# Two more places for expert weights in the last block of tokens, and the LSTM's gate inputs stored part by part

## The chip, the cores and the metric

The kernel runs on all 8 NeuronCores of one Trainium2 chip. Each core runs the same program on its own data, and no core waits for another. The time is that of one execution in microseconds on the device, taken from the slowest core; the number compared is the median of several executions.

## What is computed

Four layers work one after the other on `x` (4 sequences of 512 tokens, 256 wide), each adding its result to `x`. Each has a conditioning part and a mixture of experts. Cut to the core:

```python
x = x + moe_top2_of_8(x + x @ (base + a @ b.T))         # layer 0: a, b from the conditioning vector
h = lstm(x)                                             # layer 1: xp = x @ Wx + b
#   per token: i, f, o, g from xp_t + h @ Wh;  c = f*c + i*g;  h = o*tanh(c)
x = x + h + shared_experts(rms(h)) + top2_of_8(rms(h))  # each expert: gelu(u @ W1 + b1) @ W2 + b2, 256 -> 1024 -> 256
x = x + moe(tanh(x @ W_ih.T + h_term))                  # layer 2: 8 experts of 256 x 256
x = x + gated_moe(adapter(x))                           # layer 3: 8 experts 256 -> 128 -> 256 and a shared one
```

The LSTM is the only part in which a token depends on the token before it; everything behind it works on each token alone.

## The kernel before, in words

Two cores share one of the four sequences. Both run the first stage (layer 0 and the inputs of the LSTM's gates) and the whole LSTM, 512 steps. What follows the LSTM is done in three blocks, by the windows 0 to 230, 230 to 386 and 386 to 512 of the tokens; each core takes half of a window, so 115, 78 and 63 tokens. Products are made in fp32 quality from pairs of fp16 numbers, a high and a low part, three matmuls for one.

The order of the work is written out by hand. `first_plan` and `chunk_plan` give lists of slots; between two steps of the LSTM (`step`) each engine does one slot of other work. During window 0 this is the first stage of tiles 1 to 3 (128 tokens each) and the splitting of all weights into high and low parts, during window 1 it is block 0, during window 2 it is block 1. Block 2 has no LSTM beside it: it runs alone at the end. The engines follow one program order each and wait for one another by counting semaphores.

**The gate inputs.** `xp` makes for each of the eight gate parts and each tile a product of 128 columns (tokens) in one of three PSUM banks (`DP`). ScalarE (L715) writes its fp16 high part to `XP`, then VectorE (L1045) the low part. `XP` has 8192 fp16 numbers in a partition. Before, they lie token by token: the 16 numbers of a token (8 parts, high and low) stand together, so a write of one part for 128 tokens goes to every sixteenth element, 32 bytes apart. In each step TensorE adds the token's numbers to the three PSUM banks of the gates by a matmul with a unit matrix (L1470), 6, 6 and 4 columns, one run of neighbours each. Then come the products with the state `H` (L1457, L1462). VectorE's last instruction of a step is at L942. Tile 0 is special: its first 32 tokens are done ahead of the LSTM, and the other 96 (`xq`) in four steps of tile 1.

**The expert weights.** Ten MLP experts of layer 1 and the experts of layers 2 and 3 make `NEW` = 12 sets for a block. A set has two halves of 1 MB (for the MLPs: `W1`, then `W2`), split once and kept in device memory (`split_weights`). SyncE's queue loads them for each block into `NB` = 6 places (`EW`), in turn: set `e` of block `q` goes to place `(12 q + e) % 6`. For each set the queue first waits until the place is free: the first half by the `up` products of the set that held it, the second by its `down` products (`a_fill`, `d_fill`). TensorE waits for a half at `loaded`, once ahead of the first product of it. In block 2 sets 0 to 5 go to places that block 1 left, and sets 6 to 11 follow as sets 0 to 5 of the same block are used up.

**Resident weights** lie in `WH` and `WL` (high and low), in the order of `RESIDENT`. They are converted unit by unit (`EARLY_UNITS`), the first ones ahead of tile 0 and the others in slots of tile 0 (`LEAD_AT`), by one instruction of ScalarE and one of VectorE each.

Of the kernel before, what the change touches and what calls it, by code (L numbers as in the profile page):

```python
# [18 lines left out]
T = 512  # L19
D = 256  # L20
C = D // P
# [4 lines left out]
NQ = len(WINDOWS)  # L26
NOWN = sum(OWN)
TILES = T // P
# [6 lines left out]
NEW = NE1 + 2  # L35
HW = 2 * H1
# [3 lines left out]

NB, SPLIT_NB = 6, 3

AHEAD = 32
GATES = 4 * D
GC = GATES // P

S = 64.0
# [1 line left out]
LN_EPS = 1e-5  # L49
RMS_EPS = 1.1920928955078125e-07  # L50

RESIDENT = [("Wh_ifo", C * 768), ("Wx_g", C * 256), ("Wh_g", C * 256), ("Wx_ifo", C * 768), ("Wd", C * 512),
            ("Wu", 4 * D), ("wgate", C * E),
            ("ew3", E * D), ("Wih", C * D), ("sw12", C * D), ("sw3", D), ("gatew", C * E), ("egsg", C * (E + 1))]
OFF = {}
_at = 0
for _n, _w in RESIDENT:
# [3 lines left out]
LATE = OFF["ew3"]  # L61


EARLY_UNITS = [(4096, 1024, S), (5120, 1024, S), (6144, LATE - 6144, S), (1536, 512, 2 * S), (2048, 1024, S),
               (1024, 512, S / 2), (3072, 1024, S), (0, 1024, S / 2)]

FIRST_UNITS, LEAD_UNITS = 3, 4

LEAD_AT = {1: 4, 7: 5, 12: 6, 13: 7}
LATE_HI = len(EARLY_UNITS)  # L70
LATE_UNITS = [(a, min(RU, RES_COLS - a), S) for a in range(LATE, RES_COLS, RU)]
NPAIR = 3
# [201 lines left out]
            HI_AT[_part, _stage, _i] = len(HI_AT) + 1  # L274


class Slots:


# [13 lines left out]
def adaln_lstm_moe(nc, a, out, split):  # L293
    with ExitStack() as ctx:
# [3 lines left out]
        def sem(name):  # L298
            return ctx.enter_context(nc.semaphore(name))


        WH, WL = sb("WH", [P, RES_COLS], F16), sb("WL", [P, RES_COLS], F16)
        EW = [[sb(f"EW{h}{i}", [P, 2 * HW], F16) for i in range(NB)] for h in range(2)]
# [24 lines left out]
        IDF, IDH, IDS = sb("IDF", [P, P]), sb("IDH", [P, P], F16), sb("IDS", [P, P], F16)  # L328
# [30 lines left out]
        XP = sb("XP", [P, T * GC * 2], F16)  # L359
# [18 lines left out]
        half_in, half_free = ([sem(f"{n}{i}") for i in range(2)] for n in ("half_in", "half_free"))  # L378
        w_hi, res_lo, e_hi = sem("w_hi"), sem("res_lo"), sem("e_hi")
        split_out = [sem(f"split_out{i}") for i in range(SPLIT_NB)]  # L380
        w_in = [[sem(f"w_in{h}{i}") for i in range(NB)] for h in range(2)]
        s_ln, s_lnp, s_lnT, s_ae, s_hc, s_h, s_hd = (
            sem(n) for n in ("s_ln", "s_lnp", "s_lnT", "s_ae", "s_hc", "s_h", "s_hd"))
        f_fill, f_cols, f_rows, f_bias, dw_fill, dw_sum, dw_hi, dw_lo = (
# [3 lines left out]
        d_fill, d_hi, d_free = sem("d_fill"), sem("d_hi"), sem("d_free")  # L388
# [6 lines left out]
        l_pre, l_sum, l_gate = ([sem(f"{n}{x}") for x in "abo"] for n in ("l_pre", "l_sum", "l_gate"))  # L395
# [21 lines left out]


        def place(q, e):
            return (q * NEW + e) % NB  # L420

        def loads(q, e):
            return (q * NEW + e) // NB + (place(q, e) >= SPLIT_NB)

        def ew(half, q, e, at, n):
            t = EW[half][place(q, e)]
            return t[:, at:at + n], t[:, HW + at:HW + at + n]

        def dwp(which, c, at, n):
            o = (which * C + c) * D + at  # L430
# [3 lines left out]
        def d_at(part, stage, i=0):  # L434
            return D_AT[part, stage, i]
# [42 lines left out]
        def xp_view(part, stage, pos, v):  # L478
            lo, hi = tokens(part, stage)
            at = (part[1] - (stage == "xq")) * P  # L480
            return XP[:, :].rearrange("p (t q) -> p t q", q=2 * GC)[:, at + lo:at + hi, 2 * pos + v]

        @block.sync
        def _(sp):
            sp.dma_start(LNX[:, :], a["cond"]).then_inc(s_cond, 16)
            sp.dma_start(COL[:, :], a["cols"]).then_inc(s_cond, 16)

            def temporary(names, ready):
                for name in names:
                    sp.dma_start(tmp(name, C * D), a["tmpw"][:, TO[name]:TO[name] + C * D]).then_inc(ready, 16)  # L490

            temporary(("w1_0", "w1_3"), s_w1)

            def load(what, i, src, width):
                r, use = ring(what, i)
                if use:

                    sp.wait_ge(raw_free[r], use)
                sp.dma_start(RAW[r][:, 0:width], src).then_inc(raw_in[r], 16)

            def load_row(h):

                if h < 2:
                    sp.wait_ge(raw_free[RS], 1)
                else:
                    sp.wait_ge(half_free[h % 2], h // 2)
                sp.dma_start(HALF[h % 2], a["factors"][FUNITS + h // 2, :, h % 2 * 512:(h % 2 + 1) * 512]).then_inc(half_in[h % 2], 16)

            def store(i):

                n, u = divmod(i, UPS)
                r, use = ring("set", i)
                sp.wait_ge(raw_free[r], use + 1)
                dst, src = (w.rearrange("p (v c) -> p v c", v=2)[:, :, u % 2 * RU:(u % 2 + 1) * RU]
                            for w in (split[SPLIT[n], u // 2], EW[u // 2][n % SPLIT_NB][:, :]))
                sp.dma_start(dst, src).then_inc(split_out[n % SPLIT_NB], 16)

            rows = list(range(2 * (NPAIR - 1) * FUNITS))
            for what, i in RING:
                if what == "factor":  # L520
                    load(what, i, a["factors"][i], RU)
                    if i == FUNITS - 1:
                        sp.dma_start(RXL[0], a["x"][0:P, :]).then_inc(x_first, 16)
                        temporary(("base0",), s_base)
                        for w3 in range(NPAIR):
                            sp.dma_start(FB[w3], a["factor_bias"][:, w3 * 512:(w3 + 1) * 512]).then_inc(s_base, 16)
                        sp.dma_start(RB[:, :], a["rb"]).then_inc(s_rows, 16)
                        sp.dma_start(ROW[:, :], a["rows"]).then_inc(s_rows, 16)
                elif what == "set":
                    n, u = divmod(i, UPS)  # L530
                    load(what, i, a["stream"][SPLIT[n], :, u * RU:(u + 1) * RU], RU)
                    while rows and ROW_EVERY * rows[0] <= NPIECE * i + 1:
                        load_row(rows.pop(0))
                    if i >= RS:
                        store(i - RS)
                else:
                    o, w, _ = (EARLY_UNITS if what == "early" else LATE_UNITS)[i]
                    load(what, i, a["resident"][:, o:o + w], w)
                    if what == "early" and i == len(EARLY_UNITS) - 1:
                        for dst, src in ((B1[:, :], a["b1"]), (GAIN[:, :], a["gain"]), (OWNT[:, :], a["own_t"]),  # L540
                                         (IDXI[:, :], a["idx"])):
                            sp.dma_start(dst, src).then_inc(s_late, 16)
                        temporary(("base_down", "base_upT", "WhhT"), s_late)
                        load_row(rows.pop(0))
                        load_row(rows.pop(0))
            for i in range(NEW * UPS - RS, NEW * UPS):
                store(i)

            for i in range(SPLIT_NB):
                sp.wait_ge(split_out[i], 16 * UPS * (NEW // SPLIT_NB))  # L550
            sp.wait_ge(own_row, NQ)

            def half_set(q, e, half):
                sp.dma_start(EW[half][place(q, e)][:, :], split[e, half]).then_inc(w_in[half][place(q, e)], 16)

            def rows_out(q):
                sp.wait_ge(out_row, q + 1)
                sp.dma_start(out[OWN_AT[q]:OWN_AT[q] + OWN[q], :], RW[q][0:OWN[q], :]).then_inc(st_out, 16)

            for q in range(NQ):  # L560
                for e in range(SPLIT_NB if q == 0 else 0, NEW):

                    q0, e0 = divmod(q * NEW + e - NB, NEW)
                    part = ("chunk", q0)
                    if q0 >= 0 and e0 >= NE1:
                        sp.wait_ge(d_fill, d_at(part, "exp2" if e0 == NE1 else "hid3", E - 1) + 1)
                    elif q0 >= 0:
                        sp.wait_ge(a_fill, a_at(part, "up", (e0 + 1) * UP - 1) + 1)
                    half_set(q, e, 0)
                    if 0 <= e0 < NE1 and q0 >= 0:  # L570
                        sp.wait_ge(d_fill, d_at(part, "down", e0) + 1)
                    half_set(q, e, 1)

                if q:
                    rows_out(q - 1)
            rows_out(NQ - 1)
            sp.wait_ge(st_out, 16 * NQ)
            for half in range(2):
                for i in range(NB):
                    sp.wait_ge(w_in[half][i], 16 * (NQ * NEW // NB - (i < SPLIT_NB)))  # L580

        @block.gpsimd
        def _(g):
# [809 lines left out]
        def _(pe):  # L1393
# [49 lines left out]
            def step(t):  # L1443
                n = t + 1
# [21 lines left out]
                for (bank, at, m), read in zip(GATES3, l_gate):  # L1466
                    if t:
                        pe.wait_ge(read, t)
                    o = t * 2 * GC + 2 * at
                    PE.matmul(bank[:, 0:2 * m], IDH[:, :], XP[:, o:o + 2 * m], start=True, stop=False)  # L1470

                for c in range(C):
                    pe.wait_ge(l_hi[c], n)
# [130 lines left out]
            def chunk(q, slot):  # L1604
# [3 lines left out]
                def loaded(half, e):  # L1608

                    if loads(q, e):  # L1610
                        pe.wait_ge(w_in[half][place(q, e)], 16 * loads(q, e))

                def uT(i, j, last):
                    pe.wait_ge(hs_ready, q + 1)
# [376 lines left out]
```

## Time and profile before

| | us |
|---|---|
| median of 3 executions | 1191.08 (1190.37 to 1191.79) |
| profiled execution, its own time | 1194.94 |
| its span, slowest core (core 2) | 1192.9 |
| spans of the other cores | 1177.8 to 1188.5 |
| ahead of the LSTM (core 2) | 0 to 57.5 |
| LSTM, 512 steps | 57.5 to 1093 |
| block of 63 tokens, alone | 1093 to 1192.9 |

Rows of the profile are those of core 2. Times are from the start of its span. TensorE's clock is granted in parts of 2.4 GHz: 0.50 is 1.2 GHz. "Idle before" a group of instructions is time in which its engine did nothing ahead of them, with what ended it; "issue" stands where nothing that the profile sees ended it. Matmuls overlap one another, so their busy times say less than the distance of their starts.

### The profile page before, as it was taken

What the parts mean: (1) busy time and instruction counts of PE and PEld (TensorE: products, weight loads), DVE (VectorE), ACT (ScalarE), POOL (GpSimd) and SP (SyncE); (2) the same over time, 40 slices, a digit from 0 to 9 for tenths busy, and PEclk for the clock granted to TensorE, in tenths of its full rate; (3) what the DMA queues carried; (4) which work ended last, traced back from release to release, by engine and by line L of the source; (5) the groups of instructions that cost most, each with busy time, mean ns of one, the idle gap of its engine ahead of it and who ended that gap; (6) DMA issues with size and microseconds to landing.
All of it is one profiled execution on the core that took longest, in us unless ns stands there. A gap on an engine that the chain in (4) does not pass through costs nothing.

```text
span 1192.9 us, 56218 instructions; the slowest of 8 cores (1177.8 to 1192.9 us)
## 1 busy us (share of the span) xinstructions
PE 1051.9 (88%) x22273; PEld 951.0 (80%) x22273; DVE 880.6 (74%) x6976; ACT 588.7 (49%) x3225; POOL 22.9 (2%) x41
## 2 busy tenths in 40 slices
PE   6588898988998988789999999998999889988765
PEld 2377887887888887679999999987999888877754
DVE  1588787888888887877777777778777667777345
ACT  2354655556555555644555554433555553334631
POOL 1001000000000200000000000000000000000000
PEclk9555555555555555555555555555555555555887
DMA  9402354544366553362322322201144440210740
GB/s 272 137 4 68 93 162 132 171 135 161 93 195 187 181 170 108 126 205 83 145 108 110 144 76 107 74 22 54 38 145 180 165 171 30 74 73 18 261 153 3
DMA packets 39940, 144.12 MB, mean 121 GB/s; under 512 B 4562, under 2 KB 5234, under 8 KB 31229
## 3 DMA queue, kind: packets, MB, share of 16 engines
q1 hardware_dynamic: 39197, 139.63, 35.8%
q8 instruction: 174, 2.85, 1.0%
q0 software_dynamic: 480, 0.92, 0.3%
q14 instruction: 89, 0.73, 0.2%
HBM read 114.58 MB, written 25.43 MB: 117 GB/s over the span
## 4 chain that ended last, share of the span: by engine, by line
PE 62%; DVE 14%; issue 12%; ACT 8%; DMA 1%; SPq 1%; DVEq 1%; POOL 0%; POOLq 0%
PE DP L1528 12%; PE LGA L1457 8%; PE LGA L1462 7%; PE AP L1528 6%; PE LGB L1462 6%; PE LGB L1457 6%; PE LGO L1462 4%; PE LGO L1457 4%; PE AP L1426 4%; DVE H L938 3%; ACT TC L683 3%; DVE XP L1045 2%; DVE LGO L925 2%; ACT TOG L680 2%; ACT XP L715 2%
## 5 line engine op out<-in xcount | busy, mean ns | idle before, releaser
L678 ACT ACTIVATE TG<-LGA 128x3 f32<-128x3 f32 x512 | 88.5, 173 | 451.8 <-DVE LGA L925 451.4
L1457 PE MATMUL LGA<-H,WL 128*128 128x1 f16 x3072 | 200.1, 167 | 36.6 <-DVE H L938 19.4
L1457 PEld LDWEIGHTS LGA<-H,WL 128*128 128x128 f16 x3072 | 161.4, 105 | 56.6 <-DVE H L938 48.5
L938 DVE SCALAR_TENSOR_TENSOR H<-TOG,TC 128x1 f16<-128x1 f32 x1024 | 143.2, 163 | 81.9 <-ACT TC L683 39.9
L1457 PE MATMUL LGB<-H,WL 128*128 128x1 f16 x3072 | 194.2, 165 | 4.1 <-issue 4.1
L683 ACT ACTIVATE TC<-DC 128x1 f32<-128x1 f32 x1024 | 163.1, 200 | 9.2
L1457 PEld LDWEIGHTS LGB<-H,WL 128*128 128x128 f16 x3072 | 161.3, 104 | 3.0 <-issue 3.0
L1462 PE MATMUL LGA<-H,WH 128*128 128x2 f16 x3072 | 160.2, 167 | 2.0 <-issue 1.5
L1462 PE MATMUL LGB<-H,WH 128*128 128x2 f16 x3072 | 153.2, 165 | 2.4 <-issue 2.4
L930 DVE SCALAR_TENSOR_TENSOR WORK<-TG 128x2 f32<-128x2 f32 x1024 | 138.1, 158 | 12.6 <-ACT TG L678 6.5
L925 DVE TENSOR_REDUCE LGA<-LGA 128x3 f32<-128x6 f32 x512 | 93.9, 183 | 63.6 <-PE LGA L1462 56.2
L1528 PE MATMUL DP<-GH,EW 128*128 128x115 f16 (+2 forms) x960 | 123.1, 254 | 8.1 <-issue 8.1
L1457 PE MATMUL LGO<-H,WL 128*128 128x1 f16 x2048 | 126.0, 165 | 3.7 <-issue 3.6
L1462 PE MATMUL LGO<-H,WH 128*128 128x2 f16 x2048 | 125.6, 165 | 2.8 <-issue 2.8
L1528 PE MATMUL AP<-QH,EW 128*128 128x115 f16 (+2 forms) x960 | 124.8, 256 | 2.3 <-issue 2.3
L1470 PE MATMUL LGA<-XP,IDH 128*128 128x6 f16 x512 | 101.7, 199 | 27.7 <-ACT TG L678 18.7
L1462 PEld LDWEIGHTS LGA<-H,WH 128*128 128x128 f16 x3072 | 121.8, 105 | 4.0 <-issue 2.9
L1462 PEld LDWEIGHTS LGB<-H,WH 128*128 128x128 f16 x3072 | 121.8, 104 | 2.6 <-issue 2.5
L1470 PEld LDWEIGHTS LGA<-XP,IDH 128*128 128x128 f16 x512 | 76.7, 150 | 51.4 <-ACT TG L678 40.6
L925 DVE TENSOR_REDUCE LGO<-LGO 128x2 f32<-128x4 f32 x512 | 91.4, 178 | 23.8 <-PE LGO L1462 7.6
L1528 PE MATMUL AP<-QL,EW 128*128 128x115 f16 (+2 forms) x480 | 102.9, 255 | 5.6 <-issue 5.6
L1528 PE MATMUL DP<-GL,EW 128*128 128x115 f16 (+2 forms) x480 | 102.0, 254 | 0.0
(293 smaller groups left out, 2653.7 us busy)
## 6 DMA issues: line engine op xcount, KB each, us to landing
EW<-split_weights SPq DMA_DIRECT2D x66, 1024.0 KB, 7.8
EW<-in_stream SPq DMA_DIRECT2D x48, 512.0 KB, 4.9
split_weights<-EW SPq DMA_DIRECT2D x48, 512.0 KB, 6.2
EW<-in_factors SPq DMA_DIRECT2D x32, 256.0 KB, 5.5
EW<-in_factors SPq DMA_DIRECT2D x8, 512.0 KB, 12.2
EW<-in_resident SPq DMA_DIRECT2D x8, 512.0 KB, 13.9
EW<-in_tmpw SPq DMA_DIRECT2D x6, 256.0 KB, 9.7
EW<-in_resident SPq DMA_DIRECT2D x2, 256.0 KB, 14.1
```

The lines of the kernel that those rows point to most:

```text
L678: A_.activation(TG[:, 4 * c:4 * c + 3], (LGA, LGB)[c][:, 8:11], ACT.Tanh, scale=1.0 / 128).then_inc(l_gate[c], 1)
L680: A_.activation(TOG[:, :], LGO[:, 8:10], ACT.Tanh, scale=1.0 / 128).then_inc(l_gate[2], 1)
L683: A_.activation(TC[:, c:c + 1], DC[:, c:c + 1], ACT.Tanh, scale=0.5).then_inc(l_tanh[c], 1)
L715: A_.activation(xp_view(part, stage, pos, 0), dbank(part, stage, pos)[:, 0:hi - lo], ACT.Identity, bias=LB0[:, m:m + 1]).then_inc(d_hi, 1)
L925: V.tensor_reduce(bank[:, 8:8 + m], bank[:, 0:2 * m].rearrange("p (m v) -> p m v", v=2), AX.X, ALU.add).then_inc(summed, 1)
L930: V.scalar_tensor_tensor(WORK[:, 2 * c:2 * c + 2], TG[:, 4 * c:4 * c + 2], 1.0, TG[:, 4 * c + 2:4 * c + 4], ALU.add, ALU.mult, accum_out=D ...
L938: V.scalar_tensor_tensor(h16[:, c, 0:1], TOG[:, c:c + 1], 1.0, TC[:, c:c + 1], ALU.add, ALU.mult).then_inc(l_hi[c], 1)
L1426: ins = PE.matmul(AP_[1][:, b * R + rr:b * R + rr + 1], src[:, b * P:(b + 1) * P], HID[:, C + c:C + c + 1], start=row_ == 0 and b == 0, st ...
L1457: ins = PE.matmul(bank[:, 2 * k:2 * k + 1], wh(WL, c, at + k), h[:, 2 * c:2 * c + 1], start=False, stop=False)
L1462: ins = PE.matmul(bank[:, 2 * k:2 * k + 2], wh(WH, c, at + k), h[:, 2 * c:2 * c + 2], start=False, stop=c == C - 1 and k == m - 1)
L1470: PE.matmul(bank[:, 0:2 * m], IDH[:, :], XP[:, o:o + 2 * m], start=True, stop=False)
L1528: return PE.matmul(dst, l_, r_, start=start and j == 0, stop=stop and j == 3 * len(terms) - 1)
```

## The change

It has three parts. The first adds two places that only block 2 uses (`e % 8` in that block). Place 6 is a stretch of `WH` and `WL` that holds `Wx_g`, `Wx_ifo`, `Wd` and `Wu`, weights of the first stage; set 6 goes there once the gate inputs of tile 3 are made. Each half of it is two loads of 512 KB, one to `WH` and one to `WL`. Place 7 is `XP`; set 7 goes there once the last step of the LSTM has its gates. Sets 8 to 11 go to places 0 to 3. The second lays `XP` out part by part: one part's 512 tokens stand together, so the writes of a part go to neighbours, and the matmul with the unit matrix takes its 6 or 4 columns 512 elements (1 KB) apart. The third moves `Wx_g` beside `Wx_ifo` in `RESIDENT`, so that place 6 is one stretch; the early units become nine, with the same number of columns.

```diff
-RESIDENT = [("Wh_ifo", C * 768), ("Wx_g", C * 256), ("Wh_g", C * 256), ("Wx_ifo", C * 768), ("Wd", C * 512),
+RESIDENT = [("Wh_ifo", C * 768), ("Wh_g", C * 256), ("Wx_g", C * 256), ("Wx_ifo", C * 768), ("Wd", C * 512),
...
-EARLY_UNITS = [(4096, 1024, S), (5120, 1024, S), (6144, LATE - 6144, S), (1536, 512, 2 * S), (2048, 1024, S),
-               (1024, 512, S / 2), (3072, 1024, S), (0, 1024, S / 2)]
+EARLY_UNITS = [(4096, 1024, S), (5120, 1024, S), (6144, LATE - 6144, S), (2048, 512, 2 * S), (2560, 1024, S),
+               (1024, 512, S / 2), (3584, 512, S), (0, 1024, S / 2), (1536, 512, S)]
...
-LEAD_AT = {1: 4, 7: 5, 12: 6, 13: 7}
+LEAD_AT = {1: 4, 7: 5, 11: 6, 12: 7, 13: 8}
...
+def uses_of_places():
+    held, uses = {}, {}
+    for q in range(NQ):
+        for e in range(NEW):
+            at = (q * NEW + e) % NB if q < NQ - 1 else e % (NB + 2)
+            uses[q, e] = at, held.get(at, 0)
+            held[at] = held.get(at, 0) + 1
+    return uses
...
+        def set_half(half, at):
+            if at == RESIDENT_PLACE:
+                o = OFF["Wx_g"] + half * HW
+                return WH[:, o:o + HW], WL[:, o:o + HW]
+            if at == INPUTS_PLACE:
+                return XP[:, half * 2 * HW:half * 2 * HW + HW], XP[:, half * 2 * HW + HW:(half + 1) * 2 * HW]
+            return EW[half][at][:, 0:HW], EW[half][at][:, HW:2 * HW]
...
-            return XP[:, :].rearrange("p (t q) -> p t q", q=2 * GC)[:, at + lo:at + hi, 2 * pos + v]
+            return XP[:, :].rearrange("p (q t) -> p q t", t=T)[:, 2 * pos + v, at + lo:at + hi]
...
-                sp.dma_start(EW[half][place(q, e)][:, :], split[e, half]).then_inc(w_in[half][place(q, e)], 16)
+                at = place(q, e)
+                if at == RESIDENT_PLACE:
+                    for dst, part in zip(set_half(half, at), range(2)):
+                        sp.dma_start(dst, split[e, half, :, part * HW:(part + 1) * HW]).then_inc(w_in[half][at], 8 * 2)
+                    return
+                dst = XP[:, half * 2 * HW:(half + 1) * 2 * HW] if at == INPUTS_PLACE else EW[half][at][:, :]
+                sp.dma_start(dst, split[e, half]).then_inc(w_in[half][at], 16)
...
-                    q0, e0 = divmod(q * NEW + e - NB, NEW)
+                    if place(q, e) == RESIDENT_PLACE:
+                        sp.wait_ge(d_fill, d_at(("tile", TILES - 1), "xp", GC - 1) + 1)
+                    if place(q, e) == INPUTS_PLACE:
+                        sp.wait_ge(l_pre[2], T)
+                    q0, e0 = before(q, e)
...
-                    o = t * 2 * GC + 2 * at
-                    PE.matmul(bank[:, 0:2 * m], IDH[:, :], XP[:, o:o + 2 * m], start=True, stop=False)
+                    inputs = XP[:, :].rearrange("p (q t) -> p q t", t=T)[:, 2 * at:2 * (at + m), t]
+                    PE.matmul(bank[:, 0:2 * m], IDH[:, :], inputs, start=True, stop=False)
```

`before(q, e)` gives the set that held the same place last, and the counts that TensorE waits for at `loaded` follow the new places.

## Rows read from the trace of the kernel before

**Rows 1.** Stretches: us, busy PE, PEld, DVE, ACT, POOL; clock, DMA share, GB/s.

```profile
1110.00:1117.80 7.80, 7.77 (x254) 7.57 (x251) 4.36 (x15) 7.38 (x30) 0.00 (x0) 1.00 0.84 273
1117.80:1120.70 2.90, 0.04 (x2) 0.00 (x0) 0.58 (x2) 0.85 (x4) 0.00 (x0) 0.92 0.99 322
...
1112.00:1145.00 33.00, 22.14 (x676) 21.57 (x673) 12.05 (x43) 20.83 (x84) 0.00 (x0) 0.95 0.99 346
1145.80:1148.30 2.50, 0.00 (x0) 0.00 (x0) 1.14 (x4) 0.66 (x3) 0.00 (x0) 1.00 0.04 11
...
1151.00:1157.60 6.60, 5.52 (x38) 4.25 (x38) 3.71 (x18) 1.23 (x5) 0.00 (x0) 0.50 0.00 0
```

**Rows 2.** Waits of TensorE from 1093 to 1152 us: total us, times, longest.

```profile
PE DP L1528 <- issue: 8.1, 3, 3.2
PE AP L1528 <- issue: 6.1, 3, 2.9
```

**Rows 3.** TensorE's timeline, first matmuls after four of five stops [idle before].

```profile
1120.74 0.24 PE L1528 MATMUL AP<-QL,EW 128*128 128x63 f16 x1 [2.90 <-issue]
...
1135.58 0.23 PE L1528 MATMUL DP<-GH,EW 128*128 128x63 f16 x2 [3.25 <-issue]
...
1141.82 0.20 PE L1528 MATMUL DP<-GH,EW 128*128 128x63 f16 x1 [2.26 <-issue]
1148.33 0.19 PE L1528 MATMUL DP<-GH,EW 128*128 128x63 f16 x1 [2.57 <-issue]
```

**Rows 4.** The page: engines (busy, instructions) and a DMA queue (packets, MB).

```profile
PE 1051.9 (88%) x22273; PEld 951.0 (80%) x22273; DVE 880.6 (74%) x6976; ACT 588.7 (49%) x3225; POOL 22.9 (2%) x41
...
q8 instruction: 174, 2.85, 1.0%
```

**Rows 5.** The DMA view from 1100 to 1150 us: loads, KB, us to landing.

```profile
EW<-split_weights SPq DMA_DIRECT2D x12, 1024.0 KB, 13.8
```

**Rows 6.** VectorE's timeline around one step that writes gate inputs (start, us).

```profile
134.63 0.16 DVE L942 TENSOR_SCALAR TG<-DC 128x2 f32<-128x2 f32 x1
135.16 0.76 DVE L1045 SCALAR_TENSOR_TENSOR XP<-DP,LB,XP 128x128 f16<-128x128 f32 x1 [0.36 <-ACT XP L715]
137.10 0.16 DVE L942 TENSOR_SCALAR TG<-DC 128x2 f32<-128x2 f32 x1
138.96 0.16 DVE L942 TENSOR_SCALAR TG<-DC 128x2 f32<-128x2 f32 x1
```

**Rows 7.** ScalarE's groups by form: count, busy us, mean ns of one.

```profile
L750 ACT ACTIVATE TT<-AP,B 128x63 f32<-128x63 f32 x80 | 20.3, 305 | 17.4 <-PE AP L1528 17.2
L715 ACT ACTIVATE XP<-DP,LB 128x128 f16<-128x128 f32 x24 | 19.4, 808 | 1.3
...
L688 ACT ACTIVATE QH<-DP 128x126 f16<-128x126 f32 x3 | 0.8, 276 | 10.2 <-PE DP L1508 8.7 <-PE DP L1528 1.5
...
L767 ACT ACTIVATE TT<-AP 128x63 f32<-128x63 f32 x2 | 0.4, 214 | 0.8 <-PE AP L1528 0.8
```

**Rows 8.** VectorE's groups by form.

```profile
L1045 DVE SCALAR_TENSOR_TENSOR XP<-DP,LB,XP 128x128 f16<-128x128 f32 x24 | 18.2, 758 | 8.5 <-ACT XP L715 8.5
...
L950 DVE SCALAR_TENSOR_TENSOR QL<-DP,QH 128x126 f16<-128x126 f32 x3 | 0.9, 290 | 3.2 <-ACT QH L688 3.2
```

**Rows 9.** VectorE's timeline: ends of steps around three steps with xq.

```profile
71.89 0.16 DVE L942 TENSOR_SCALAR TG<-DC 128x2 f32<-128x2 f32 x1
...
80.71 0.16 DVE L942 TENSOR_SCALAR TG<-DC 128x2 f32<-128x2 f32 x1
```

**Rows 10.** VectorE's timeline ahead of the LSTM.

```profile
53.97 3.47 DVE L1045 SCALAR_TENSOR_TENSOR XP<-DP,LB,XP 128x32 f16<-128x32 f32 x8 [0.87 <-ACT XP L715]
```

**Rows 11.** TensorE's timeline, two matmuls of gate inputs in one step.

```profile
601.82 0.17 PE L1470 MATMUL LGB<-XP,IDH 128*128 128x6 f16 x1
601.85 0.17 PE L1470 MATMUL LGO<-XP,IDH 128*128 128x4 f16 x1
```

**Rows 12.** Waits over the LSTM, 60 to 1093 us: total us, times, longest.

```profile
PEld LGA L1457 <- DVE H L938: 48.5, 185, 0.5
```

More of the change, by code:

```diff
@@ L41 @@
 NB, SPLIT_NB = 6, 3
+RESIDENT_PLACE, INPUTS_PLACE = NB, NB + 1
 AHEAD = 32
@@ L274, with before @@
             HI_AT[_part, _stage, _i] = len(HI_AT) + 1
+def uses_of_places():
[6 more added lines that the diff above has]
+    return uses
+USES = uses_of_places()
+def before(q, e):
+    at, k = USES[q, e]
+    return next((x for x in USES if USES[x] == (at, k - 1)), (-1, 0))
 class Slots:
@@ L380, in adaln_lstm_moe @@
         split_out = [sem(f"split_out{i}") for i in range(SPLIT_NB)]
-        w_in = [[sem(f"w_in{h}{i}") for i in range(NB)] for h in range(2)]
+        w_in = [[sem(f"w_in{h}{i}") for i in range(NB + 2)] for h in range(2)]
         s_ln, s_lnp, s_lnT, s_ae, s_hc, s_h, s_hd = (
@@ L419, in place, with load_count @@
         def place(q, e):
-            return (q * NEW + e) % NB
+            return USES[q, e][0]
         def loads(q, e):
-            return (q * NEW + e) // NB + (place(q, e) >= SPLIT_NB)
+            return USES[q, e][1] + (place(q, e) >= SPLIT_NB)
+        def load_count(q, e):
+            return 16 * loads(q, e) * (2 if place(q, e) == RESIDENT_PLACE else 1)
+        def set_half(half, at):
[5 more added lines that the diff above has]
+            return EW[half][at][:, 0:HW], EW[half][at][:, HW:2 * HW]
         def ew(half, q, e, at, n):
-            t = EW[half][place(q, e)]
-            return t[:, at:at + n], t[:, HW + at:HW + at + n]
+            hi, lo = set_half(half, place(q, e))
+            return hi[:, at:at + n], lo[:, at:at + n]
         def dwp(which, c, at, n):
@@ L578, in _ @@
             for half in range(2):
-                for i in range(NB):
-                    sp.wait_ge(w_in[half][i], 16 * (NQ * NEW // NB - (i < SPLIT_NB)))
+                for i in range(NB + 2):
+                    q, e = [x for x in USES if USES[x][0] == i][-1]
+                    sp.wait_ge(w_in[half][i], load_count(q, e))
         @block.gpsimd
@@ L1610, in loaded @@
                     if loads(q, e):
-                        pe.wait_ge(w_in[half][place(q, e)], 16 * loads(q, e))
+                        pe.wait_ge(w_in[half][place(q, e)], load_count(q, e))
                 def uT(i, j, last):
```

## The prediction, made blind

> **What bounds the kernel now.** I read the stretches by stage first, then TensorE's waits in the last block, then its timeline there, then the DMA queues, and last the steps of the LSTM. The reader is to see two things.
>
> The last block of 63 tokens begins when the LSTM ends, near 1093 us. From 1112 to 1145 us the DMA share is 0.99, and in the middle of that TensorE stands still for 2.90 us with two instructions started [rows 1]. That looks like waiting for weights. But the waits view names no DMA: 14.2 us are put down to "issue", that is, to nothing visible [rows 2]. The timeline has five such stops of 2.3 to 3.3 us, 13.4 us together [rows 3]; each falls inside a product, after one or two of its matmuls, where the code has no wait. And during the last of them, 1145.8 to 1148.3 us, the DMA share is 0.04: every weight had landed [rows 1]. So TensorE lacks instructions, not weights. One queue carries instructions in pieces of 16 KB (2.85 MB in 174), and 2 x 22273 instructions of TensorE in 174 pieces are 256 each [rows 4]. At 254 matmuls in 7.8 us [rows 1] a piece (128 matmuls with their weight loads) lasts 3.9 us; from the end of the fourth stop to the start of the fifth are 1148.33 - 2.57 - 1141.82 = 3.94 us [rows 3]. One piece, one stop: the next piece comes late as long as 12 loads of 1 MB, 13.8 us from issue to landing, stand in the same engines [rows 5]. The fifth stop fits too: its piece was asked for while the loads still ran.
>
> The LSTM's chain is the other bound, 512 steps. A bare step takes 1.86 us; one in which VectorE writes gate inputs (XP) takes 2.47 us, and there VectorE sat idle 0.36 us for ScalarE's half of the write [rows 6].
>
> **Part 1, XP part by part.** Both writes of XP now go to neighbouring elements instead of every sixteenth. A strided write costs ScalarE 808 ns for 128 elements; a contiguous one of 126 costs 276 ns without a bias, and a bias adds 305 - 214 = 91 ns [rows 7]: new price about 0.37 us. VectorE pays 758 ns; the same operation with a contiguous output of 126 elements takes 290 ns [rows 8]. In the step of [rows 6] ScalarE's write began near 134.32 us (135.16 less 0.81, and the hop); it would end at 134.69, before VectorE is free (134.79), and VectorE's would end near 135.09. The old one ended at 135.92 and cost 0.61 us, so the chain needs VectorE only at 135.31: the write disappears behind the matmuls. There are 24 such steps (x24 in [rows 8]), eight in each of tiles 1 to 3. Taken at 1.88 us instead of 1.86: 24 x 0.59 = 14.2 us; bounds 12 and 14.6.
>
> The 96 rest tokens of tile 0 (xq) stand in four steps of tile 1. Three of these take 80.71 - 71.89 = 8.82 us [rows 9], 3.24 more than bare steps. Their seven products are 42 matmuls of 96 columns, 3.4 us at the 1.2 GHz of the granted clock 0.50, of which three steps hide 0.3 to 0.5 us each; 1.9 to 2.5 stay. Gain 0.7 to 1.3 here, and 0.6 in the fourth step: 1.6 us. Ahead of the LSTM VectorE writes eight times 32 tokens in 3.47 us, 0.43 each [rows 10]; with three banks going round PE, ScalarE and VectorE I estimate 0.30: 1.1 us, bounds 0.5 and 1.6.
>
> What it adds: the matmul that brings XP into PSUM (three a step, 6, 6 and 4 columns) now reads columns 1 KB apart. No row shows a strided read by TensorE. These matmuls follow one another at 0.03 us [rows 11]. Nearest row: a strided write costs 808 / 128 = 6.3 ns an element in all, and (808 - 370) / 128 = 3.4 ns over a contiguous one. Six times 3.4 is 20 ns, inside the 30; six times 6.3 is 38 ns, 8 over. Added whole, 16 columns would be 101 ns a step. Who pays: TensorE's weight load stood waiting for H in 185 of 512 steps, 0.26 us each [rows 12], and these hide it; 327 pay in full. Bounds 0 and 327 x 0.101 = 33 us; I take 0.5, since the pitch covers the nearer price, and 5 us (two of three matmuls 8 ns over) go into the range. The Trainium skill speaks against this read (SBUF — State Buffer, "Door 1: The DMA port swizzle"): memory is read in lines of 16 bytes, and each access that crosses into a new line pays. The writes agree with it; what the matmul pays no row shows; it would be rival (d).
>
> **Part 2, two more places.** Set 6 goes over the weights of the first stage, free since tile 3, and set 7 over XP, free after the last step. In SyncE's queue set 6 stands behind the wait for set 5, so it loads some 25 us ahead of the LSTM's end; set 7's wait holds the queue until that end, and behind it are only loads that wait for this block's experts and the output rows, for which nothing waits. Four loads of 1 MB leave the loaded stretch. But sets 8 to 11 are now released by experts 0 to 3, exactly as 6 to 9 were: the first eight loads keep their times, and only the last four vanish. At 11 MB in 33 us [rows 1] the loads end about 11 to 12 us earlier, near 1135. The first two stops stay, the third, which ends at 1135.6, mostly stays; the fourth and fifth go: 2.26 + 2.57 = 4.8 us [rows 3]. What is late next is the pace of matmuls and ScalarE. From 1151 to 1157.6 the clock was 0.50 after a stop and a wait [rows 1]; without the stop part of it may run at 2.4 GHz: 1.0 us, bounds 0 and 2.5. Against it: 2 MB more beside LSTM steps can hold up a piece of instructions; nearest row a stop of 2.3 us [rows 3], bounds 0 and 2.3, taken 0.7, a third of one. Set 7's load lies under the serial start of the block, which has no weights to wait for.
>
> The Trainium skill says of such pieces (Runtime: NRT & Kernel Launch, "Instruction fetch mechanics") that the sequencer brings 16 KiB blocks by its own queue and that crossing one is mostly hidden. By that rule the stops would be waits for weights, rival (b); the stop at DMA share 0.04 disagrees.
>
> **Part 3, the order of the first weights.** One conversion of 1,024 columns becomes two of 512, on ScalarE, VectorE and SyncE's queue: one more fixed cost on each, but VectorE can begin after half a unit. Counted at nothing, bounds -0.3 and +0.3; the cover is the matmuls of out0, without which 0.2 us would show.
>
> **Sum.** 14.2 + 1.6 + 1.1 + 4.8 + 1.0 - 0.7 - 0.5 = 21.5 us. The profiled execution took 1194.9 us (span 1192.9, 2.0 around it), 3.9 over the median of 1191.1. So 1173.4 for an execution like it, and 1169.6 against the median, from which the rivals are reckoned too.
>
> **The rivals.**
> (a) The stops come from TensorE's pace alone, at any load, or the early loads give back as much as they save. For: the fifth stop lies in an idle DMA. Against: no such stop from 1110 to 1117.8. Part 2 gives nothing: 1191.1 - 16.4 = 1174.7.
> (b) The stops are waits for weights after all; all five go: 13.4 in place of 4.8, and 1161.0. Against: [rows 2] and the row of 1145.8.
> (c) The writes of XP are slow for another reason than their stride. Part 1 gives nothing: 1191.1 - 4.6 = 1186.5. Against: the rows of 290 and 276 ns.
> (d) Slower: TensorE's strided read is not covered by the weight load and costs the whole 101 ns in the 327 steps without slack. 33 us against 22: 1202. It decides from 22 / 327 = 67 ns a step. Against: even at a write's whole price the two reads of six columns come out only 8 ns over the pitch [rows 7, 11].
>
> **How the numbers follow.** Forecast 0.68 (its own range 1164 to 1176), (a) 0.15, (b) 0.08, (c) 0.06, (d) 0.03. The range 1162 to 1178 takes in the forecast and (a) and leaves 0.17 out. A measurement of this kernel tells about 0.2% from no change, 2.4 us. Faster by more: all but (d) and the tail of (c), 0.95; within 0.02; slower 0.03.
>
> **What would show it.** Right: XP's writes near 0.37 and 0.30 us; steps with them within 0.1 us of bare ones; the matmul of XP still at 0.03 us pitch; two or three stops in the last block instead of five, none after the loads end. Wrong: no stops at all (b), five still (a), writes over 0.6 us (c), bare steps over 1.9 us (d).

## The result, and the profile after

The changed kernel takes 1169.76 us (1168.25 to 1170.27, four executions) against 1191.43 us of the kernel before: a ratio of 0.9818, 95% interval 0.9804 to 0.9832, 21.7 us less. The forecast was 1169.6. That the total came out to 0.2 us is luck: it hides misses of opposite sign, so the parts come first. The traces have all eight cores; the mean over them is steadier than the slowest one, and all stage times below are such means.

| stage (mean of 8 cores, us) | before | after | gain | forecast |
|---|---|---|---|---|
| start, to the end of the first step | 59.2 | 58.3 | 0.9 | 1.1 |
| LSTM, the other 511 steps | 1026.5 | 1009.1 | 17.4 | 14.2 + 1.6 - 0.5 - 0.7 = 14.6 |
| last block | 98.2 | 94.5 | 3.7 | 4.8 + 1.0 = 5.8 |
| of it, stops of TensorE without a wait | 9.9 in 4.4 | 6.8 in 3.1 | 3.1 | 4.8 |

(A stop is counted where TensorE stands over 0.3 us for nothing that it waits for, within 70 us of the LSTM's end.) The lines below are of core 6, the slowest after; its LSTM ends at 1071.3 us. Lines of the helpers have moved down by 45: L715 is L760 now, L1045 is L1090, L942 is L987, L1470 is L1515, L1528 is L1573. (The experiments' edits move lines by a few more: L1534, L1575, L1577 and L1579 below are this last line too, and L1507 and L1513 are L1462.)

The writes of XP, groups by form (count, busy us, mean ns), beside [rows 7, 8]:

```profile
L760 ACT ACTIVATE XP<-DP,LB 128x128 f16<-128x128 f32 x24 | 8.8, 368 | 1.3
L1090 DVE SCALAR_TENSOR_TENSOR XP<-DP,LB,XP 128x128 f16<-128x128 f32 x24 | 8.4, 350 | 0.0
```

808 ns became 368, 758 became 350, and VectorE no longer waits for ScalarE's half (8.5 us idle before, 0.0 now). VectorE's timeline around one such step, beside [rows 6]:

```profile
127.94 0.16 DVE L987 TENSOR_SCALAR TG<-DC 128x2 f32<-128x2 f32 x1
129.80 0.16 DVE L987 TENSOR_SCALAR TG<-DC 128x2 f32<-128x2 f32 x1
129.88 0.35 DVE L1090 SCALAR_TENSOR_TENSOR XP<-DP,LB,XP 128x128 f16<-128x128 f32 x1
131.65 0.16 DVE L987 TENSOR_SCALAR TG<-DC 128x2 f32<-128x2 f32 x1
133.51 0.16 DVE L987 TENSOR_SCALAR TG<-DC 128x2 f32<-128x2 f32 x1
```

The step with the write takes 131.65 - 129.80 = 1.85 us, as do its neighbours. Over all cores the 24 steps went from 2.458 to 1.862 us, 14.3 us together.

TensorE's matmuls of gate inputs in one step, beside [rows 11]; then its waits for H over the LSTM, beside [rows 12]:

```profile
600.03 0.17 PE L1515 MATMUL LGB<-XP,IDH 128*128 128x6 f16 x1
600.06 0.17 PE L1515 MATMUL LGO<-XP,IDH 128*128 128x4 f16 x1
```

```profile
PEld LGA L1502 <- DVE H L983: 40.8, 173, 0.5
```

The strided read costs nothing that the steps show: over 512 steps the median distance of these two starts is 28 ns before and after, that of the first two 72 and 73 ns.

VectorE's timeline ahead of the LSTM, beside [rows 10], and the ends of steps around three with rest tokens, beside [rows 9]:

```profile
54.50 2.66 DVE L1090 SCALAR_TENSOR_TENSOR XP<-DP,LB,XP 128x32 f16<-128x32 f32 x8 [0.73 <-ACT XP L760]
...
71.02 0.16 DVE L987 TENSOR_SCALAR TG<-DC 128x2 f32<-128x2 f32 x1
...
78.22 0.16 DVE L987 TENSOR_SCALAR TG<-DC 128x2 f32<-128x2 f32 x1
```

The last block: TensorE's timeline at its three stops, with the last matmul ahead of the second, then two stretches in the columns of [rows 1]:

```profile
1098.40 0.20 PE L1573 MATMUL AP<-QL,EW 128*128 128x63 f16 x1 [3.34 <-issue]
...
1102.19 0.19 PE L1573 MATMUL AP<-QH,WL 128*128 128x63 f16 x1
1106.63 0.19 PE L1573 MATMUL AP<-QL,WH 128*128 128x63 f16 x1 [4.25 <-issue]
...
1112.95 0.20 PE L1573 MATMUL DP<-GH,WH 128*128 128x63 f16 x1 [0.85 <-issue]
```

```profile
1102.40:1106.60 4.20, 0.00 (x0) 0.00 (x0) 1.01 (x4) 0.53 (x3) 0.00 (x0) 1.00 0.98 373
...
1114.00:1121.00 7.00, 7.00 (x232) 6.95 (x229) 3.49 (x12) 6.61 (x28) 0.00 (x0) 1.00 0.02 5
```

The second stop is the telling one. Its product reads WH and WL, the new place of set 6. That set had landed 17 us before the LSTM ended, 48 us before this stop, and seven matmuls that read the same two tiles had just run. It can't be a wait for weights. Once the loads are over, TensorE runs 7.00 of 7.00 us on this core.

### The profile page after: what moved, and what is told of

Its sections match the earlier page's. It is cut to its first block, busy times and chain, and to the rows that moved or that the text cites. A ratio compares the mean times of both kernels' runs of the same rounds, so it can differ in the third digit from the quotient of the medians.

```text
span 1166.2 us, 56225 instructions; the slowest of 8 cores (1154.1 to 1166.2 us)
## 1 busy us (share of the span) xinstructions
PE 1047.8 (90%) x22273; PEld 947.8 (81%) x22273; DVE 876.6 (75%) x6977; ACT 578.9 (50%) x3226; POOL 22.6 (2%) x41
## 4 chain that ended last, share of the span: by engine, by line
PE 66%; DVE 13%; issue 11%; ACT 7%; DMA 2%; SPq 1%; DVEq 1%; POOL 0%; POOLq 0%
PE DP L1573 12%; PE LGA L1502 9%; PE LGA L1507 8%; PE AP L1573 6%; PE LGB L1507 6%; PE LGB L1502 6%; PE AP L1471 5%; PE LGO L1507 4%; PE LGO L1502 4%; DVE H L983 4%; ACT TC L728 3%; DVE LGO L970 3%; ACT TOG L725 2%; DMA EW<-in_resident 2%; ACT TG L723 1%
## 5 line engine op out<-in xcount | busy, mean ns | idle before, releaser
L1507 PE MATMUL LGA<-H,WH 128*128 128x2 f16 x3072 | 160.3, 167 | 2.5 <-issue 1.9
L1507 PE MATMUL LGB<-H,WH 128*128 128x2 f16 x3072 | 153.0, 165 | 2.2 <-issue 2.2
L970 DVE TENSOR_REDUCE LGA<-LGA 128x3 f32<-128x6 f32 x512 | 86.5, 169 | 65.6 <-PE LGA L1507 56.3
L1507 PE MATMUL LGO<-H,WH 128*128 128x2 f16 x2048 | 125.6, 165 | 1.7 <-issue 1.7
L1507 PEld LDWEIGHTS LGA<-H,WH 128*128 128x128 f16 x3072 | 122.0, 105 | 4.7 <-issue 3.8
L1507 PEld LDWEIGHTS LGB<-H,WH 128*128 128x128 f16 x3072 | 121.7, 104 | 2.4 <-issue 2.4
L1515 PE MATMUL LGA<-XP,IDH 128*128 128x6 f16 x512 | 103.0, 201 | 20.7 <-ACT TG L723 11.1
L1573 PE MATMUL AP<-QH,EW 128*128 128x115 f16 (+2 forms) x896 | 119.2, 259 | 2.1 <-issue 2.1
L1573 PE MATMUL DP<-GH,EW 128*128 128x115 f16 (+2 forms) x896 | 118.9, 258 | 0.8 <-DVE GL L1193 0.6
L1515 PEld LDWEIGHTS LGA<-XP,IDH 128*128 128x128 f16 x512 | 79.1, 154 | 44.0 <-ACT TG L723 33.6
L970 DVE TENSOR_REDUCE LGO<-LGO 128x2 f32<-128x4 f32 x512 | 86.7, 169 | 20.4 <-PE LGO L1507 3.1
L1573 PE MATMUL AP<-QL,EW 128*128 128x115 f16 (+2 forms) x448 | 97.9, 257 | 4.1 <-issue 4.1
L1573 PE MATMUL DP<-GL,EW 128*128 128x115 f16 (+2 forms) x448 | 98.2, 258 | 0.2 <-issue 0.2
```

Of the source, the lines that this page charges most:

```text
L970: V.tensor_reduce(bank[:, 8:8 + m], bank[:, 0:2 * m].rearrange("p (m v) -> p m v", v=2), AX.X, ALU.add).then_inc(summed, 1)
L1507: ins = PE.matmul(bank[:, 2 * k:2 * k + 2], wh(WH, c, at + k), h[:, 2 * c:2 * c + 2], start=False, stop=c == C - 1 and k == m - 1)
L1515: PE.matmul(bank[:, 0:2 * m], IDH[:, :], inputs, start=True, stop=False)
L1573: return PE.matmul(dst, l_, r_, start=start and j == 0, stop=stop and j == 3 * len(terms) - 1)
```

## The experiments

Each kernel ran beside the kernel before on the same chip. All stage times and stops are means of eight cores.

| kernel | start | LSTM | last block | stops: us, number | time | ratio to before (95%) |
|---|---|---|---|---|---|---|
| e1 layout alone | 58.8 | 1009.3 | 98.4 | 10.3, 4.5 | 1172.5 | 0.9842 (0.9824 to 0.9859) |
| e2 places alone | 59.5 | 1025.9 | 94.3 | 7.2, 3.1 | 1186.7 | 0.9960 (0.9948 to 0.9973) |
| e3 no late loads | 58.8 | 1010.0 | 86.0 | 0, 0 | 1161.0 | 0.9745 (0.9727 to 0.9762) |
| e4 loads unread | 58.7 | 1009.1 | 93.9 | 6.7, 3.2 | 1168.4 | 0.9814 (0.9789 to 0.9838) |
| e5 two sets later | 58.9 | 1008.6 | 89.8 | 3.4, 2.1 | 1167.3 | 0.9780 (0.9756 to 0.9804) |
| e8 one new place | 58.5 | 1008.6 | 96.4 | 9.0, 4.1 | 1172.7 | 0.9840 (0.9823 to 0.9858) |
| e7 two in flight | 59.0 | 1010.1 | 93.3 | 6.3, 3.4 | 1169.2 | 0.9798 (0.9775 to 0.9821) |
| e6 one in flight | 58.9 | 999.3 | 89.2 | 4.4, 3.9 | 1152.2 | 0.9665 (0.9649 to 0.9682) |
| e9 one, last set late | 58.6 | 999.9 | 89.4 | 3.7, 3.2 | 1150.6 | 0.9657 (0.9641 to 0.9674) |
| e10 one, no new places | 58.9 | 1000.1 | 102.7 | 1.7, 1.6 | 1165.2 | 0.9789 (0.9773 to 0.9806) |
| e11 512 KB, one in flight | 58.2 | 996.7 | 103.1 | 0.7, 0.9 | 1164.2 | 0.9774 (0.9757 to 0.9790) |
| e12 mixed | 58.6 | 997.2 | 91.6 | 5.6, 3.6 | 1153.6 | 0.9692 (0.9668 to 0.9717) |

### The two parts, each alone

e1 is the kernel before with the two places of the code that set the layout; e2 is the changed kernel with these put back.

```diff
-            return XP[:, :].rearrange("p (t q) -> p t q", q=2 * GC)[:, at + lo:at + hi, 2 * pos + v]
+            return XP[:, :].rearrange("p (q t) -> p q t", t=T)[:, 2 * pos + v, at + lo:at + hi]
...
-                    o = t * 2 * GC + 2 * at
-                    PE.matmul(bank[:, 0:2 * m], IDH[:, :], XP[:, o:o + 2 * m], start=True, stop=False)
+                    inputs = XP[:, :].rearrange("p (q t) -> p q t", t=T)[:, 2 * at:2 * (at + m), t]
+                    PE.matmul(bank[:, 0:2 * m], IDH[:, :], inputs, start=True, stop=False)
```

> The kernel before with the gate inputs laid out part by part alone: no new places, the old order of the first weights. Theory (the writes were limited by their stride, and TensorE's strided read is covered): the 24 steps that write gate inputs take 1.86 us instead of 2.46, which is 14.3 us; the four steps of the 96 rest tokens give 2.2 us and the eight writes ahead of the LSTM 0.9; the last block stays at 98 us with four or five stops. 17.4 us less than before, 1174. Rival 1: part of the shorter LSTM and of the earlier start comes from the new order of the first weights; then the start stays near 59.2 us and the time is 1175 or more. Rival 2: the two places shortened the LSTM too (their loads leave a stretch of steps); then the steps behind number 230 differ from those of the changed kernel and the sum of the parts is less than 21.5.

> The changed kernel with the gate inputs laid out token by token as before: the two places and the new order of the first weights alone. Theory: LSTM and start as before the change (24 steps at 2.46 us), three stops of TensorE in the last block instead of four or five, 6.8 us a core instead of 9.9; the last block near 94.5 us instead of 98.2: 1187.7. As forecast (4.8 us of stops, 1.0 of clock, 0.7 given back): 1186. Rival, the places give nothing and the last block is shorter for another reason: 1191.

e1: 18.2 us less than before; e2: 4.0 less; together 22.2, and the whole change gave 21.7. No interaction of the parts is seen at this precision. All of the LSTM's gain is the layout's: 1009.3 us with it alone, 1025.9 without it. The new order of the first weights, absent in e1, shows nothing: starts of kernels that have order and layout lie between 58.2 and 59.0 us, e1's at 58.8; a start is thus known to some 0.8 us. Groups by form of e1, and of e2:

```profile
L715 ACT ACTIVATE XP<-DP,LB 128x128 f16<-128x128 f32 x24 | 8.8, 367 | 1.3
```

```profile
L760 ACT ACTIVATE XP<-DP,LB 128x128 f16<-128x128 f32 x24 | 19.4, 808 | 1.3
```

### Are the stops late instructions, waits for weights, or TensorE's own pace?

e3 leaves out the loads of sets 8 to 11; e4 keeps them, lets nobody wait for them and reads other places for these sets. In both the last block computes with the wrong weights for sets 8 to 11, so their times serve the argument alone:

```diff
             def half_set(q, e, half):
+                if q == NQ - 1 and e >= NB + 2:                                   # e3
+                    return
...
-            hi, lo = set_half(half, place(q, e))
+            hi, lo = set_half(half, place(q, e - 4 if q == NQ - 1 and e >= NB + 2 else e))   # e4
...
-                    if loads(q, e):
+                    if loads(q, e) and not (q == NQ - 1 and e >= NB + 2):         # both
```

> The changed kernel without the loads of sets 8 to 11 in the last block; the products of these sets read what the places still hold, so the outputs of the last block are not the reference's. Theory (TensorE's instructions come late behind weight loads): the stops go with the loads, the last block takes 94.5 - 6.8 = 87.7 us, and the time is near 1163. Rival (a), TensorE's own pace asks for instructions faster than they come, at any load: three stops stay, 1169.8. Rival (b), the stops are waits for weights: they go, 1163.

> The changed kernel with all its loads, but the products of sets 8 to 11 in the last block read the places of sets 4 to 7 and wait for none of the last loads; the outputs of the last block are not the reference's. No product waits for the eight loads any more, which still run. Theory (instructions come late behind the loads): three stops of 2 to 3 us stay at the same places, the last block near 94.5 us, 1169.8. Rival (a), pace alone: the same here. Rival (b), waits for weights: the stops go as they go without the loads, 1163.

Without the loads there is no stop on any core; with loads that no product waits for, all stops are there. The row of a stretch of e3 (core 0, columns of [rows 1]) against TensorE's timeline at the first stop of e4 (core 2):

```profile
1089.50:1115.00 25.50, 25.22 (x781) 24.48 (x778) 13.66 (x47) 23.47 (x95) 0.00 (x0) 0.98 0.03 8
```

```profile
1100.70 0.24 PE L1573 MATMUL AP<-QL,EW 128*128 128x63 f16 x1 [3.06 <-issue]
```

So rival (b), waits for weights, is out (e4), and rival (a), pace alone, too (e3). What stops TensorE is traffic of loads that it does not need. The records of the instruction queue tie each stop to a piece: on all cores, before the change and after it, every counted stop ends 1.0 to 1.6 us (median 1.4) after the end of a 16 KB record of that queue. e3's last block is 8.5 us shorter, of which stops are 6.8. The clock agrees with the rest, which no run takes apart: between 17 and 57 us after the LSTM's end TensorE has 1.2 GHz for 3.6 us in e3 and for 8.5 in the changed kernel (means of the cores).

### How much each place brings, and loads that can wait

e8 has one of the two places, e5 holds back the last two sets:

```diff
-            at = (q * NEW + e) % NB if q < NQ - 1 else e % (NB + 2)
+            at = (q * NEW + e) % NB if q < NQ - 1 else e % (NB + 1)               # e8
...
+                    if q == NQ - 1 and e == NE1:                                  # e5
+                        sp.wait_ge(a_fill, a_at(("chunk", q), "up", NE1 * UP - UP - 1) + 1)
+                    if q == NQ - 1 and e == NE1 + 1:
+                        sp.wait_ge(d_fill, d_at(("chunk", q), "down", NE1 - 1) + 1)
```

> The changed kernel with one new place (over the first stage's weights) instead of two: sets 7 to 11 of the last block follow in the places of sets 0 to 4, ten late loads of 1 MB instead of eight. Theory: the loads end 5 to 6 us later, three or four stops, 8.3 us of them a core, halfway between the kernel without new places (10.3) and with two (6.7); the last block near 96.2 us, 1171.5. Rival, the place over the gate inputs brings nothing, since its load begins only when the LSTM ends: 1169.5. Rival, it brings everything: 1173.5.

> The changed kernel with the last two sets of the last block loaded later: set 10 once the first products of expert 8 are done, set 11 once the last expert is done, since their products begin 55 and 69 us after the LSTM. Theory (TensorE's instructions come late behind weight loads): only sets 8 and 9 still load amid the experts, up to some 30 us after the LSTM; the first two stops stay, the third goes, and set 10 may bring a short one near the end: 4.5 us of stops a core instead of 6.7, the last block near 92 us instead of 94.2, 1167. Rival, pace alone or a fixed number of stops: three stops, 1169.5. Rival, the late sets are now waited for: the last block gets longer by up to 6 us, 1175.

With twelve loads amid the experts (e1), ten (e8), eight (the changed kernel), four and two more near the end (e5), and none (e3), there are 10.3, 9.0, 6.8, 3.4 and 0 us of stops, and the last block takes 98.4, 96.4, 94.5, 89.8 and 86.0. e8's 1172.7 lies between 1171.5 and the rival's 1173.5, so its time alone doesn't separate them; its last block, 96.4, is the theory's. In e5 the last block gained 4.7 us a core and the time 2.5: on the slowest core of the profiled execution set 10 brought a long stop. Its timeline:

```profile
1119.15 0.21 PE L1577 MATMUL DP<-GH,EW 128*128 128x63 f16 x1 [4.05 <-issue]
```

### How many loads are in flight

SyncE's queue waits for the landing of the load before (e6), or of the one before that (e7), in all blocks:

```diff
+            flying = []
+
             def half_set(q, e, half):
+                if len(flying) >= 1:                                              # e7: 2
+                    q1, e1, half1 = flying[-1]                                    # e7: -2
+                    sp.wait_ge(w_in[half1][place(q1, e1)], load_count(q1, e1))
+                flying.append((q, e, half))
```

> The changed kernel with one expert load in flight at a time in all blocks: SyncE's queue waits for the landing of a load before it issues the next. Theory in its first form (a piece of instructions waits behind all loads that are queued): it now waits behind one load at most, so that the stops of the last block fall below 1.5 us each, 3 us a core instead of 6.7, and those amid the LSTM (9 to 13 us a core in 11 or 12 stops) fall by a third: 1162. In its second form (a piece shares the DMA engines with whatever runs, however much is queued): the stops keep their size while a load runs and the loads spread over more time, 1169 to 1172. Rival, a load arrives too late: a wait of TensorE that names a DMA in the last block, over 1172.

> As the run with one load in flight, but two. First form of the theory: the last block's stops shrink in part (two loads take 7 to 8 us to land where twelve took 13.8), the LSTM's stay as they are, since its loads come in pairs: 1167. Second form: as the changed kernel, 1169.5.

e6 is 17.6 us faster than the changed kernel, more than any form of the theory gave: 9.8 in the LSTM and 5.3 in the last block, and its slowest core lies closer to the others (2.8 us over their mean in its four executions, 5.8 in the changed kernel's). Beside the LSTM the stops without a wait fall from 11.0 us a core to 1.5. Two in flight change nothing that can be measured. So a piece of instructions doesn't wait behind everything that is queued (two in flight would have helped). Nor does it share the engines with whatever runs and get slower by it: from 18 to 37 us after the LSTM the record of a piece lasts 0.94 us in the changed kernel, 1.04 in e6 and 1.00 in e3, without loads (medians).

What is late is its beginning, and the DMA records tell what that waits for. Of the 42 pieces fetched in e6 on the eight cores from 18 to 47 us after the LSTM, 31 began from 1.9 us before a load landed to 0.3 us after it, 11 began 4.2 us or more before the next landing, when its packets had hardly begun, and none in between. 22 of the 42 began while no packet of a load was moving. In e7 none of the 32 that began while loads ran did, and 28 of them began between the first and the last end record of one load (each load leaves 16, one an engine; from the first to the last are 1.2 us, and a load lands every 3.5). So a piece that comes amid a load's transfer begins at that transfer's end; with one in flight the engines then pause, some 1.5 us from the last end record to the next load's first packet, and a piece that comes in the pause goes at once; with two there is no such pause. Whether a piece of e7 lets one transfer pass or two isn't shown.

The Trainium skill says that a DMA engine takes the queues in turn and finishes a whole packet of one before it goes to the next (DMA: Bandwidth & Descriptors, "Queues, rings and completion order"). The records of e6 and e7 agree (none of the 42 pieces of e6 began in the middle of a load, and 28 of the 32 of e7 at the end of one); how large such a packet is here no run shows.

TensorE's waits for "issue" in the last block of e6 (core 1), of the changed kernel (core 6), and the loads amid the experts in the DMA view of the one and of the other (count, KB, us to landing):

```profile
PE DP L1579 <- issue: 4.0, 3, 1.7
PE AP L1579 <- issue: 1.5, 2, 0.7
```

```profile
PE AP L1573 <- issue: 8.3, 3, 4.2
PE DP L1573 <- issue: 1.1, 2, 0.9
```

```profile
EW<-split_weights SPq DMA_DIRECT2D x6, 1024.0 KB, 5.2
```

```profile
EW<-split_weights SPq DMA_DIRECT2D x8, 1024.0 KB, 11.9
```

(One entry of 0.7 us in each of the two AP lines is no late piece: it stands ahead of the first expert in every kernel.)

The weight loads of TensorE during the LSTM wait for nothing visible in the same way. The waits of the weight loads from 497 us to 1055 us, of the changed kernel (core 6), then of e6 (core 1):

```profile
PEld LGA L1507 <- issue: 3.6, 4, 1.5
...
PEld LGB L1507 <- issue: 2.4, 2, 2.1
PEld LGO L1507 <- issue: 1.8, 1, 1.8
```

```profile
PEld LGA L1513 <- issue: 0.6, 2, 0.3
...
PEld LGO L1513 <- issue: 0.4, 1, 0.4
```

### Smaller loads, and the best version

e11 cuts each load in two of 512 KB and keeps one in flight; e10 is e1 with one load in flight; e9 is e6 with set 11 held back as in e5; e12 is e11 with both halves together behind the LSTM.

```diff
+                for part in range(2):                                             # e11
+                    if flying:                                                    # e12: and not (part and q == NQ - 1 and e > RESIDENT_PLACE)
+                        sp.wait_ge(*flying[-1])
+                    sp.dma_start(dst[part], split[e, half, :, part * HW:(part + 1) * HW]).then_inc(w_in[half][at], 16)
+                    flying.append((w_in[half][at], load_count(q, e) - 16 * (1 - part)))
```

> The changed kernel with every expert load of 1 MB cut into two of 512 KB and one of these in flight at a time, in all blocks. Theory (a piece of instructions waits behind the weights in flight ahead of it): the stops shrink again, from 1.1 us of one to 0.6, 2 us a core in the last block instead of 4.4; in the LSTM nothing is left to gain (999 us a core). But the last block's weights come at 512 KB in 3.3 us, 43 us for the expert sets behind 8 us: TensorE may wait for a load by name near 43 us after the LSTM, 0 to 6 us. 1150 to 1156. Rival (the share of the time that loads run counts, not what is in flight): stops as with 1 MB.

> The kernel before with the gate inputs part by part and one expert load in flight at a time, but without the two new places. Theory: the LSTM gets the same 10 us shorter as with the two places (999 us a core); in the last block twelve loads one after the other at 5 us each end 68 us after the LSTM, those of the experts 53 us after it, 10 us later than the experts ask for them, and TensorE waits for DMAs by name: the last block near 104 us instead of 98.4, 1168. So the two places are worth 16 us with one load in flight, and 2.7 to 4 without. Rival, the waits take the place of the stops one for one: the last block 98 us, 1161.

> The changed kernel with one expert load in flight at a time in all blocks, and set 11 of the last block loaded only when its last expert is done. With one load in flight alone the time was 1152.2 against 1191.7 of the kernel before (ratio 0.9665), with 4.4 us of stops a core in the last block. Theory: the last of these stops goes, some 1 us a core: 1151, ratio 0.9657. Rival, the late set is waited for (its two loads take 10 us, its products begin 20 us after the experts' end): no, or not by more than the measurement sees; above 1153 would show it.

> The changed kernel with loads of 512 KB one at a time beside the LSTM (up to set 6 of the last block, 996.7 us a core for the LSTM with such loads) and 1 MB at a time after it (two halves together; 89.2 us for the last block with one 1 MB load in flight). Theory: each stage keeps what it had in the run that it is taken from: start 58.6, LSTM 996.7, last block 89.2, 1144.5 us a core instead of 1147.3 with 1 MB throughout, 1149.5 in time against 1191.4 of the kernel before, ratio 0.9645. Rival: the loads ahead of the last block now come late (they take 7 to 8 us a megabyte instead of 5), its first products wait, and the time is 1152 or more.

e11 has 0.7 us of counted stops a core, but that is no measure of the smaller loads: where TensorE waits for weights by name, as it does in e10 and e11, a late piece can hide behind the wait, and e10, with 1 MB at a time, has only 1.7. From 18 to 34.5 us after the LSTM, ahead of these waits, the stops are 4.0 us a core in the changed kernel, 4.4 in e7, 1.5 in e6, 1.1 in e10 and 0.5 in e11. So loads of half the size do shorten the stops. But the DMA share in this stretch falls too, 0.99, 0.92, 0.56, 0.52 and 0.42, though each load of e11 is issued as soon as the one before has landed; the size of the transfer ahead and the rival's share of the time are not told apart by e11. Its time, 1164.2, missed the range of 1150 to 1156: half a load takes 3.7 us where 3.3 were reckoned (medians), and the weights are late by more than the 6 us allowed. TensorE's waits of e11 (core 6) and of e10 (core 0):

```profile
PE DP L1575 <- issue: 12.3, 3, 10.6
PE DP L1575 <- DMA EW<-split_weights: 5.0, 1, 5.0
```

```profile
PE AP L1534 <- DMA EW<-split_weights: 7.2, 2, 5.1
PE DP L1534 <- issue: 5.7, 2, 4.6
```

Here a wait for weights does name the DMA. The longest entry under "issue" is a wait too: the first product of set 10, on core 6 of e11 released 65.7 us after the LSTM, when that set's last load landed. In e10 it is the same with twelve loads at 5 us: 102.7 us of last block, where 104 were expected. The two places are thus worth 1165.2 - 1152.2 = 13.0 us with one load in flight, and 2.7 to 4.0 without. e9 can't be told from e6, though its stops are 0.7 us shorter. e12 got its LSTM, 997.2, but not its last block, 91.6 for 89.2, and its 1153.6 lies with the rival's "1152 or more". The rival's reason, late weights, is not what its slowest core shows: no wait there names a DMA. Half of the loss stands in the stops (5.6 us a core against 4.4 in e6). Two transfers of 512 KB are in flight there where e6 has one of 1 MB; whether that is the cause, and where the other half lies, stays open. The best are e6 and e9: 0.9665 and 0.9657 of the kernel before, 18 and 19 us below the changed kernel.

## Why the prediction came out, step by step

- **XP's writes: right.** 368 ns for ScalarE (0.37 forecast) and 350 for VectorE (0.30, hidden), 14.3 us for 14.2. Rival (c) is out. The start's eight writes of 32 tokens took 2.66 us instead of 3.47 [rows 10], 0.8; the stage gained 0.9 for 1.1, about as much as starts of one kind differ.
- **The 96 rest tokens: too small.** The three steps of [rows 9] took 8.82 us and now take 78.22 - 71.02 = 7.20; with the fourth step the gain is 2.2 us for 1.6, above the bound of 1.9. The step that failed is "of which three steps hide 0.3 to 0.5 us each": 1.6 us stay over three bare steps, where 3.4 us of matmuls at the granted 1.2 GHz were reckoned, so each step hid 0.6.
- **The strided read: nothing, for 0.5.** Rival (d) is out. The Trainium skill's rule of 16-byte lines (SBUF — State Buffer, "Door 1: The DMA port swizzle") fits the writes, 808 against 368 ns. Of this read no price shows in the time: the second six-column matmul's mean went from 172.5 to 176.1 ns, its distance to the next not at all.
- **Two more megabytes beside the LSTM: nothing, for 0.7.** Its last 51 steps, in which they load, take 101.8 us before and 101.7 after.
- **The stops: mechanism right, size wrong.** Late instructions behind loads (e3, e4), about three stops instead of four to five, as forecast. "None after the loads end" holds on seven cores; on core 2 one of 0.6 us begins 4.6 us after the last landing, and why is open. (The prediction puts each stop after one or two matmuls of its product; the fourth and fifth came after three or more. That none of the five carries a wait holds.) But the term of 4.8 us was too large: it was read from core 2, which had the most stops of the eight, 13.4 us where the mean is 9.9, in an execution 3.9 us over the median. On core 2 the change gave 6.3 us, from the slowest core of one profiled execution to that of the other 13.4 - 8.4 = 5.0, but on the mean 3.1, and in time the places alone gave 4.0.
- **The clock: 0.3 for 1.0.** Between 17 and 57 us after the LSTM, 1.2 GHz for 9.1 us before and 8.5 after; 0.6 us less at half the clock are worth 0.3.
- **The sum.** LSTM 2.8 us more than forecast, last block 2.1 less, start 0.2 less: 22.0 for 21.5. Of the LSTM's excess, 0.7 are steps that write gate inputs and 1.2 the two prices that weren't paid; the last 0.9 lies spread over the other steps, less than kernels with the same layout differ by (1008.6 to 1010.1). The total was right to 0.2 us because the misses met.
- **What the forecast did not see:** it took 13.8 us from issue to landing as the reason for late instructions. The records of e6 and e7 show the transfer in progress instead, and the same stops cost the LSTM some 10 us, which stood in no term.

## What to carry to other kernels

Where an engine stops in the middle of a product for "issue" while big loads run, look at the instruction queue: its pieces wait for the load in transfer. Hold loads to one in flight where there is time for it; here a few lines on SyncE's queue were worth 17.6 us beside the 21.7 of the whole change, and they made its second part worth 13 us instead of 3 to 4. And size a random stop by all cores and more than one execution, not by the slowest core of one.

## What the runs showed of the hardware

- Instructions. In the last block TensorE crosses its pieces of 256 instructions without a stop over 0.3 us when no load runs (e3), and a stop beside 1 MB loads costs 1.1 to 2.3 us (4.4 in 3.9 stops of e6, 10.3 in 4.5 of e1). The Trainium skill's "mostly hidden" (Runtime: NRT & Kernel Launch, "Instruction fetch mechanics") holds for the first case alone.
- A load of 1 MB alone takes 5.1 us from issue to landing (eight of ten 4.8 to 6.1, e6), one of 512 KB 3.7 to 3.8 (3.6 to 4.5, e11); in the changed kernel's last block, with several in flight, 11.9.
- The slowest core lies 2.2 to 3.3 us over the mean of the eight in the executions of e6, 4.5 to 6.9 in those of the kernel before beside it, 4.3 to 6.5 in those of the changed kernel. The profiled execution of the kernel before, with 9.0, was an extreme one.
